# Inverse square roots on VectorE: one Newton step and one third-order step in place of three Newton steps

## The edit

The generator of inverse roots takes one Newton step with all its terms scaled by a constant (0.375 to the power 0.2) and then one step of third order, instead of three equal Newton steps. The steps after the start value are seven operations instead of nine, still each dependent on the one before. The number of steps in the semaphore count of a slot iteration follows.

```diff
@@ -45,7 +45,8 @@
 RSQRT_MAGIC = 0x5F3759DF
-NEWTON = 3
+CUBE_GAIN = 0.375 ** 0.2
+RSQRT_STEPS = 7
@@ -1643,19 +1644,35 @@
             dve = nc.vector
             ch.step(dve.tensor_scalar(y.bitcast(I32), v.bitcast(I32), -0.5, float(RSQRT_MAGIC), ALU.mult, ALU.add))
             k = ch.n
-            for _ in range(NEWTON):
-                ch.settle(k)
-                ch.step(dve.tensor_tensor(t, y, y, ALU.mult))
-                k = ch.n
-                yield
-                ch.settle(k)
-                ch.step(dve.scalar_tensor_tensor(t, t, -0.5, v, ALU.mult, ALU.mult))
-                k = ch.n
-                yield
-                ch.settle(k)
-                ch.step(dve.scalar_tensor_tensor(y, t, 1.5, y, ALU.add, ALU.mult))
-                k = ch.n
-                yield
+            c = CUBE_GAIN
+            ch.settle(k)
+            ch.step(dve.tensor_tensor(t, y, y, ALU.mult))
+            k = ch.n
+            yield
+            ch.settle(k)
+            ch.step(dve.scalar_tensor_tensor(t, t, -0.5 * c, v, ALU.mult, ALU.mult))
+            k = ch.n
+            yield
+            ch.settle(k)
+            ch.step(dve.scalar_tensor_tensor(y, t, 1.5 * c, y, ALU.add, ALU.mult))
+            k = ch.n
+            yield
+            ch.settle(k)
+            ch.step(dve.tensor_tensor(t, y, y, ALU.mult))
+            k = ch.n
+            yield
+            ch.settle(k)
+            ch.step(dve.tensor_tensor(t, t, v, ALU.mult))
+            k = ch.n
+            yield
+            ch.settle(k)
+            ch.step(dve.scalar_tensor_tensor(t, t, -1.25 / c ** 3, t, ALU.add, ALU.mult))
+            k = ch.n
+            yield
+            ch.settle(k)
+            ch.step(dve.scalar_tensor_tensor(y, t, 1.875 / c, y, ALU.add, ALU.mult))
+            k = ch.n
+            yield
             ch.settle(k)
@@ -2510,7 +2527,7 @@
-        SLOT_STEPS = 2 + 3 * NEWTON + 2 * 2 + 2 * 1 + 2 * 1 + 8 * 3
+        SLOT_STEPS = 2 + RSQRT_STEPS + 2 * 2 + 2 * 1 + 2 * 1 + 8 * 3
```

## The program it belongs to

```python
def _layernorm(x, axis=-1, eps=1e-05):
    m = jnp.mean(x, axis=axis, keepdims=True)
    v = jnp.var(x, axis=axis, keepdims=True)
    return (x - m) / jnp.sqrt(v + eps)

def rmsnorm(x, w, eps=EPS):                       # in stage 0
    return x * jax.lax.rsqrt(jnp.mean(x * x, axis=-1, keepdims=True) + eps) * w

# stage 0
Pn = rmsnorm(P, input_norm_w)
k_proj = Pn @ Wk.T
v_proj = Pn @ Wv.T
for _ in range(NUM_ITERS):                        # 3
    sn = rmsnorm(slots, slot_norm_w)
    q_proj = sn @ Wq.T
    ...
    slots = gru_cell(updates, slots, gru_wih, gru_whh, gru_bih, gru_bhh)

x = x + jnp.tanh(g_xattn[0]) * _L0_xattn_ref(_layernorm(x, axis=-1), ctx_1024, ...)
x = x + jnp.tanh(g_ffn[0]) * _L0_ffn_ref(_layernorm(x, axis=-1), ...)
...
x = x + jnp.tanh(g_xattn[3]) * _L3_xattn_ref(_layernorm(x, axis=-1), ctx_1024, ctx_1024, ...)
x = x + jnp.tanh(g_ffn[3]) * _L3_ffn_ref(_layernorm(x, axis=-1), ...)
```

## Baseline

| | before |
|---|---|
| time, median of 3 runs | 1421.3 us (1417.33 to 1427.06) |
| the profiled execution's own time | 1419.9 us |
| its span | 1418.1 us |
| PE busy | 1224.5 us (86%) |
| DVE busy | 714.2 us (50%), 2061 instructions |
| ACT busy | 451.0 us (32%) |
| POOL busy | 293.5 us (21%) |
| chain that ended last | PE 67%, DVE 15%, issue 6%, ACT 4%, DMA 3% |

### Profiler output for the unedited kernel

One profiled execution on the slowest core, in us unless ns is written; L12 is line 12 of the kernel. 1 busy time (PEld: TensorE's weight loads), 2 busy tenths in 40 slices (PEclk: granted clock), 3 DMA queues, 4 the chain that ended last, 5 costly groups with the idle time before them and its releaser, 6 DMA issues.

```text
span 1418.1 us, 19383 instructions
## 1 busy us (share of the span) xinstructions
PE 1224.5 (86%) x6360; PEld 762.7 (54%) x6361; DVE 714.2 (50%) x2061; ACT 451.0 (32%) x842; POOL 293.5 (21%) x347
## 2 busy tenths in 40 slices
PE   6999999999876998998988669999567698998983
PEld 4534434434442444443443659999556456877762
DVE  7274473468864346645752521111367642454556
ACT  3322223223534345434434113333232211322320
POOL 2111111130021001101000041111113662355560
PEclk9999999999977999999998579999877799999997
DMA  9999999000000000000100845555239223454438
GB/s 300 337 338 332 330 334 307 33 1 1 1 0 1 1 0 1 1 0 1 33 1 1 260 154 194 181 183 177 85 99 311 90 89 108 125 150 145 142 115 303
DMA packets 140424, 186.75 MB, mean 132 GB/s; under 512 B 8672, under 2 KB 124896, under 8 KB 140224
## 3 DMA queue, kind: packets, MB, share of 16 engines
q1 hardware_dynamic: 130800, 159.28, 36.5%
q0 software_dynamic: 9552, 26.52, 5.1%
HBM read 83.71 MB, written 102.06 MB: 131 GB/s over the span
## 4 chain that ended last, share of the span: by engine, by line
PE 67%; DVE 15%; issue 6%; ACT 4%; DMA 3%; SPq 2%; POOL 1%; another core or an unknown queue 1%; POOLq 0%; DVEq 0%; ACTq 0%
PE psum L1971 13%; PE psum L1247 6%; PE psum L1258 6%; PE psum L2182 5%; PE psum L2239 3%; DVE arena L2780 2%; PE psum L919 2%; PE psum L2263 2%; PE psum L2216 2%; PE psum L2164 2%; PE psum L1964 2%; PE psum L1999 2%; PE psum L1038 2%; PE psum L930 2%; PE psum L1057 2%
## 5 line engine op out<-in xcount | busy, mean ns | idle before, releaser
L1971 PE MATMUL psum<-arena 128*128 128x512 f32 x432 | 198.6, 609 | 0.0
L2780 DVE TENSOR_REDUCE arena<-psum 128x4 f32<-128x616 f32 x128 | 102.1, 798 | 114.6 <-PE psum L2182 113.3
L1971 PEld LDWEIGHTS psum<-arena 128*128 128x128 f32 x432 | 80.3, 192 | 114.0 <-issue 113.2
L2182 PE MATMUL psum<-arena 32*128 32x308 f32 x512 | 109.5, 506 | 25.6 <-DVE arena L2780 24.2
L1165 POOL DMA_INDIRECT ys<-xnT,arena x96 | 92.4, 962 | 109.5 <-DVE xnT L1142 84.8
L2366 ACT ACTIVATE arena<-psum,arena 128x512 f32<-128x512 f32 x72 | 49.1, 686 | 166.2 <-PE psum L1971 156.5
L2457 ACT ACTIVATE arena<-psum 128x2048 f32<-128x2048 f32 x40 | 75.0, 1875 | 62.8 <-PE psum L2220 45.8
L2182 PEld LDWEIGHTS psum<-arena 32*128 32x128 f32 x512 | 42.1, 198 | 92.8 <-DVE arena L2780 59.5
L1038 PE MATMUL psum<-arena,xn 128*128 x384 | 87.2, 380 | 2.5 <-ACT xn L1088 1.9
L1247 PEld LDWEIGHTS psum<-side,arena 128*128 128x128 f32 x736 | 87.4, 195 | 2.7 <-ACT side L1292 1.6
L1247 PE MATMUL psum<-side,arena 128*128 128x128 f32 x736 | 87.8, 279 | 1.0 <-ACT side L1292 1.0
(11 more groups left out here) (402 smaller groups left out, 2077.0 us busy)
## 6 DMA issues: line engine op xcount, KB each, us to landing
xs<-zeros SPq DMA_DIRECT2D x8, 8576.0 KB, 60.3
arena<-in_W SPq DMA_DIRECT2D x31, 1024.0 KB, 11.9
xn<-xs SPq DMA_DIRECT2D x64, 134.0 KB
arena<-in_gate_up SPq DMA_DIRECT2D x4, 2048.0 KB
arena<-ys SPq DMA_DIRECT2D x4, 2048.0 KB, 14.9
arena<-xs SPq DMA_DIRECT2D x32, 134.0 KB
arena<-in_down SPq DMA_DIRECT2D x4, 1024.0 KB, 5.5
xs<-zeros SPq DMA_DIRECT2D x1, 2990.0 KB, 18.4
```

Source lines behind the costliest of these rows:

```text
L1971: ins = pe.matmul(bank[dict(hn=4, r=5, z=6, xn=7)[k]][:], lhs[:, cols], r, start=(start and n == 0), stop=(stop and n == len(w) - 1))
L2182: ins = pe.matmul(bank[4 + i][:, 0:2 * M].rearrange("p (h m) -> p h m", h=2), qhT[rows, n % 3, c, t * P:(t + 1) * P], keys[rows, l, c, b, ...
L2780: dve.tensor_reduce(neg[:, n % 2, t, 2 * pair:2 * pair + 2, 2 * c:2 * c + 2], psum[:, 4:6, 0:2 * M].rearrange("p b (h m) -> p b h m", h=2) ...
```

## Timing with the edit

About level: a run takes 0.43% less time than it did.

| | before | after |
|---|---|---|
| median of 20 runs each, measured together | 1424.35 us (1409.98 to 1431.66) | 1417.71 us (1404.81 to 1422.77) |
| ratio | | 0.9957, 95% interval 0.9936 to 0.9978 |
| span of the profiled execution | 1418.1 us | 1415.8 us |
| DVE busy, instructions | 714.2 us, 2061 | 702.2 us, 1989 |

The changed kernel is faster by 0.43%: 1424.35 x 0.0043 = 6.1 us, with the interval 3.1 to 9.1 us. The ratios, here and under the experiments, leave out runs more than 1.5% above the fastest run of the same kernel, which are two of twelve with the short root everywhere but in the attentions, three of ten with nine operations in seven pieces, and none of the changed kernel.

What follows compares the result with a forecast made beforehand. TensorE was taken to bound most of the kernel, inverse roots mattering only where TensorE or ScalarE waits for a norm. 1.0 + 0.4 + 2.5 = 3.9 us at most, taken as 3.3 from 1421.3, gave 1418 us, range 1410 to 1425.

Steps and rivals of the forecast that it cites:

- The context's root and the interleaved norms at the start: At the start, all waits for VectorE: about 1.0 us from the context's root, 0.4 us from two interleaved layer norms.
- The slot iterations: No gain expected: nine or seven small operations fit under TensorE's 3.54 us of scores, which don't need the root.
- An exposed norm: In a layer norm that is exposed, an operation starts every 0.19 us, so two fewer give 0.38 us.
- the different cut of the pieces: Other norms are in VectorE's slack or only cut pieces differently between the maximum reductions; taken as nothing.
- One norm before the single-head attention: One exposed layer norm ahead of the single-head attention, on the chain before 1022 us, to give 0.38 us.
- one or two others: Allowance for one or two further exposed norms, places not named, at 0.38 us each.
- that at the end of the attentions: One exposed layer norm at the end of the attentions, to give 0.38 us.
- The count behind it: Exposed norms: three in the second attention, two single ones, one or two others; six or seven times 0.38, about 2.5 us.
- The way to the other side: Work shifts between maximum reductions; TensorE granted 0.7 instead of 0.9 in one more 35 us slice, about 10 us longer, 1428 us.

## Afterwards

### Why the prediction was right in its time and wrong in its terms

The prediction was 1418 us, 3.3 us less than before, and no change beyond 1%. The time came out at 1417.71 us and the change within 1%. Measured together with it, the kernel before took 1424.35 us and not the 1421.3 us of its first three runs, so the gain was 6.1 us (3.1 to 9.1), and the predicted 3.3 us lies at the low end of that. That the time itself was hit within 0.3 us is luck: the starting point was 3 us too low and the gain about 3 us too small, and the two cancel. The terms were off on both sides, too high at the start and too low in the attentions.

**Main cause.** The kernel is faster because VectorE reaches the end of layer norms sooner at places where ScalarE and TensorE wait for them. The traces put the gain at about 3.6 us where the two 16-head attentions meet, in three blocks of sixteen maximum reductions (blocks 3, 4 and 5 of eight), 2.5 us in the single-head attention, 0.4 us in each of two single norms, and 0.7 us at the start; the sum, 7.6 us, lies inside the measured interval. With the short root in the attentions alone, the three blocks changed and the single-head stretch did not (115.7 us against 115.2 before); with it everywhere else, the single-head stretch changed (112.6 us) and the blocks did not (46.84 us against 46.85 for the first of them). So the two largest terms come from their own norms.

1. *The context's root and the interleaved norms at the start were to give 1.4 us.* For ScalarE's first normalising this was a little high: it began at 20.0, 19.4 and 19.3 us in the three kernels with the short root there, and at 20.5, 20.6 and 20.8 us in the three without, 1.1 us less on average. In the changed kernel's own trace it is only 0.5 us, as VectorE there waited twice, 0.37 and 0.38 us, for TensorE's key and value products; the chain before had named VectorE alone. Of the 1.1 us only 0.7 us is left, on average, at the first matrix products of the slot iterations: 50.1, 49.3 and 49.2 us against 50.3, 49.9 and 50.6 us. The two groups overlap, so this 0.7 us is rough.

2. *The slot iterations were to give nothing.* Right. The spreading of the root's result starts as soon as TensorE is done with the scores, in both kernels.

3. *An exposed norm was to give its own two operations, 0.38 us, and the different cut of the pieces nothing.* This is the step that failed. In the attentions a norm is handed out in pieces, one operation of the root each, behind the maximum reductions. In blocks 3 to 5 the pieces of two norms form one queue, from which every maximum reduction takes four, and whatever is left when ScalarE's normalising comes is made at once, with ScalarE waiting. Two operations fewer in each of two roots shorten that queue by four pieces, and all four come off its exposed end: the interval behind a block's 14th reduction, 3.39 us, became 2.61 us. The other part is an accident of position. With nine pieces the addition of epsilon came while GpSimd added a row of 128x1024, and took 0.79 us for 0.16, ending with GpSimd's operation. With seven pieces it comes just behind it, and the interval behind the 10th reduction went from 2.22 to 1.68 us. Together a block lost 1.25 us (46.85 to 45.60) or 1.17 us (44.61 to 43.44) and not 0.38; the third block, in which TensorE ran at half clock for a moment after the change, shows the same 2.61 us after its fourteenth reduction and is counted with 1.17 us. Cutting the nine operations into seven pieces gave 0.80 us of the 1.25 without removing any operation; removing two operations and keeping nine pieces gave 0.40 us, which is the predicted 0.38. The two nearly add up (1.20 us): the cut, which the prediction took as nothing, is two thirds of this term. The block behind these three had the collision too; with nine operations in seven pieces its interval behind the 10th reduction went from 2.15 to 1.68 us. In the changed kernel TensorE ran at a lower clock there, so this is not in the sum.

4. *One norm before the single-head attention, and one or two others, were to give 0.38 us each.* The single norm was right (0.39 us), and so was that at the end of the attentions (0.4 us). The count behind it was short: in the single-head attention the chain before runs through all nine operations of six norms, and a seventh, not on the chain, acts through GpSimd. A small VectorE operation ends there with GpSimd's row addition, which follows that norm; with the norm ending 0.38 us sooner it took 0.27 us and not 0.65. The five steps of this stretch that end with TensorE waiting are 2.5 us shorter together, and they are so in all three kernels with the short root there, whatever the clock. The rows for this stand in the trace of the kernel before.

5. *The way to the other side, TensorE at a lower clock.* It exists, and is of the size named, but the change did not bring it: the mean granted clock was 0.910 over the 20 timed runs of the changed kernel and 0.910 over 35 of the kernel before (last section).

On the collision, the Trainium skill's page "SBUF — State Buffer", section "Who interferes with whom", says that VectorE and GpSimd share a pair of ports to SBUF, that a tensor_scalar can take it in one of its modes, and that whoever comes second then waits for the other's whole instruction. By that rule an addition that starts under a row addition ends with it, and the trace agrees: 0.03 us after GpSimd's end before the change, and 0.02 us after it in the run with seven operations in nine pieces. Of the 32 additions of epsilon in the kernel before, five start with 0.7 us or more of a row addition still to come, and all five end 0.02 to 0.03 us after it, one of them after 1.11 us.

What stays open: the timed ratios are too wide to confirm the parts one by one (the two kernels with the short root in one half of the places came to 0.9951 and 0.9965, each with about 0.35% to either side, and together more than the whole). The parts rest on the traces, for the blocks at stretches of full clock.

Much of the spread of the times is clock. Each run also lists its mean granted clock, and over the 99 such runs of the six kernels a run is about 13 us longer for each 0.01 of clock less. Compared at equal clock by that slope, which makes these estimates, the changed kernel is 7.7 us faster than before (6.2 to 9.1), close to the 7.6 us of the traces. But the short root in the attentions alone comes to 7.0 us (5.5 to 8.4) and the short root everywhere else to 1.6 us (-0.6 to 3.7), where the traces account for about 4.0 and 3.6 us. So the whole fits, and how it divides between the attentions and the rest is not settled.

The last stage stays open too. From its first expert product to the end it holds no root, and yet took 216.8 to 219.5 us in the three kernels with the short root in the norms ahead of it, and 220.7 to 223.4 us in the three with the long one. One profile of each kernel can't tell whether the change moves the arrival of the gathered rows, or the executions merely differ.

### What to carry to other kernels

Where work is cut into pieces and slipped behind other work with a fixed budget, an operation that is removed anywhere in the queue comes off its exposed end; count the pieces that are left at the point where someone waits, not the operations of one item. Fewer, larger pieces do the same, but cost where the work in front is not free: with nine operations in seven pieces the interval behind the 11th reduction grew by 0.4 us. Count exposed items stage by stage from the chain of waits, also in stages that seem far from the change. And when a small operation has a mean far above its median (the addition of epsilon in the kernel before, 0.27 us against 0.17), see which other engine's instruction ends with it.

### What the runs showed of the hardware

TensorE's clock differs between executions of the very same instructions. From the first scores of the slot iterations to the first maximum reduction, the kernel before took:

```profile
50.30:388.60 338.30, 325.17 (x1005) 140.37 (x1004) 205.09 (x451) 100.75 (x162) 41.72 (x63) 0.98 0.65 196
```

and the kernel with the short root in the attentions alone, whose slot iterations are those of before:

```profile
49.90:398.00 348.10, 335.01 (x1005) 143.93 (x1003) 205.09 (x450) 100.59 (x161) 41.72 (x63) 0.95 0.64 191
```

The numbers of instructions are the same, VectorE's busy time is 205.09 us in both, and the granted clock is 0.98 against 0.95: 9.8 us from the clock alone, more than the whole gain of the change. The six profiles fell into two groups here, 338.3 us twice and 347.3 to 348.1 us four times. All three with the short root in the slot iterations are in the longer group, and one of three with the long root, so the profiles alone leave open whether the change makes the longer one more frequent; the equal mean clock of the timed runs (0.910 before and after) speaks against it. In the blocks of the attentions, by contrast, an interval between two reductions repeats to 0.05 us as long as TensorE is at full clock.
